# Two expert layers with attention: blocks ordered by token groups, part of the second attention inside the first block loop

**Profile.** How to read it: one execution, slowest core, us unless ns; L and a number is a source line. 1 busy time by engine, 2 the same in 40 slices (tenths; PEclk the granted TensorE clock), 3 DMA queues, 4 the chain that set the end, 5 groups by cost and what they waited for, 6 DMA issues and landing times.

```text
span 729.9 us, 15774 instructions
## 1 busy us (share of the span) xinstructions
PE 671.3 (92%) x5140; PEld 498.0 (68%) x5140; DVE 475.9 (65%) x1382; ACT 315.9 (43%) x665; POOL 382.7 (52%) x502
## 2 busy tenths in 40 slices
PE   7999999999998889999996999999999799999990
PEld 4565666666666578899975555655654499999990
DVE  3466787887887858897777777777666233333336
ACT  3344454454434232232322476656564354444440
POOL 5312275765657635667662367666655245445552
PEclk9899999999999869999998799999999899999996
DMA  7821101211200458888872000000001788877788
GB/s 175 249 41 10 9 20 31 33 26 26 30 28 28 105 162 250 276 274 255 251 229 59 5 26 30 28 21 23 31 29 45 217 258 264 272 234 231 227 256 242
DMA packets 102119, 91.34 MB, mean 125 GB/s; under 512 B 52952, under 2 KB 85848, under 8 KB 101720
## 3 DMA queue, kind: packets, MB, share of 16 engines
q1 hardware_dynamic: 86375, 68.80, 34.4%
q0 software_dynamic: 8640, 17.84, 7.0%
q10 hardware_dynamic: 7025, 3.70, 1.9%
HBM read 69.13 MB, written 22.72 MB: 126 GB/s over the span
## 4 chain that ended last, share of the span: by engine, by line
PE 68%; DVE 15%; DMA 4%; ACT 4%; issue 4%; SPq 3%; POOL 2%; POOLq 0%; DVEq 0%; ACTq 0%
PE pair L1377 38%; PE pair L1683 11%; PE pair L1380 8%; PE pair L1735 5%; DVE sm L1131 4%; DVE smax L1127 4%; DMA xr<-xs_sorted 2%; PE pair L1483 2%; PE pair L1498 2%; DVE bns L1077 1%; PE pair L1414 1%; PE pair L1418 1%; ACT L857 1%; DMA xeT_all<-in_ctxT 1%; DMA xa<-y_tok 1%
## 5 line engine op out<-in xcount | busy, mean ns | idle before, releaser
L634 POOL DMA_INDIRECT y_tok<-ysb,xr x142 | 137.2, 966 | 117.9 <-DVE ysb L1047 88.8
L561 POOL DMA_INDIRECT xs_sorted<-xa,slot_i x128 | 131.7, 1029 | 87.9 <-DVE slot_i L954 52.9
L1377 PE MATMUL pair<-xT,w_all 128*128 128x256 f32 (+1 forms) x640 | 140.1, 364 | 0.0
L1377 PEld LDWEIGHTS pair<-xT,w_all 128*128 128x128 f32 x640 | 110.7, 198 | 9.6
L1683 PEld LDWEIGHTS pair<-w_all,hT 128*128 128x128 f32 x852 | 106.7, 192 | 3.6 <-issue 0.4
L1683 PE MATMUL pair<-w_all,hT 128*128 128x128 f32 x852 | 108.4, 276 | 0.2 <-DVE hT L1034 0.2
L811 ACT ACTIVATE hT<-pair,w_all 128x256 f32<-128x256 f32 (+1 forms) x160 | 62.6, 448 | 75.6 <-PE pair L1377 74.7
L1026 DVE COPY xT<-pair 128x256 f32<-128x256 f32 (+1 forms) x80 | 31.5, 394 | 93.3 <-PE pair L1380 90.4
L1127 DVE TENSOR_REDUCE smax<-pair 128x8 f32<-128x616 f32 x64 | 50.4, 788 | 29.3 <-PE pair L1377 29.0
L1377 PE MATMUL pair<-xeT_all,w_sh 128*128 128x512 f32 x128 | 69.4, 624 | 0.0
L828 ACT ACTIVATE hS<-pair,w_sh 128x512 f32<-128x512 f32 x64 | 44.0, 688 | 55.9 <-PE pair L1377 55.1
(11 more groups left out here) (199 smaller groups left out, 1090.5 us busy)
## 6 DMA issues: line engine op xcount, KB each, us to landing
w_all<-in_w SPq DMA_DIRECT2D x40, 578.0 KB
w_all<-in_w SPq DMA_DIRECT2D x40, 450.0 KB
xa<-y_tok SPq DMA_DIRECT2D x32, 256.0 KB, 5.0
xr<-xs_sorted SPq DMA_DIRECT2D x62, 130.0 KB
y_tok<-ysb,xr POOLq DMA_INDIRECT x142
xs_sorted<-xa,slot_i POOLq DMA_INDIRECT x128, 2.4
out<-x_sb ACTq DMA_DIRECT2D x8, 256.0 KB, 3.2
xs_sorted<-in_pads SPq DMA_DIRECT2D x12, 130.0 KB, 4.2
```

The costliest lines, as they stand in the source:

```text
L561: g.indirect_dma_start(xs_dram[l], bass.IndirectOffsetOnAxis(ap=slot_i[:, i:i + 1], axis=0), xa[:, GT * c + j // TOPK, j % TOPK, :], None) ...
L634: g.indirect_dma_start(y_dram[l], bass.IndirectOffsetOnAxis(ap=xr[u % NXR][:, t, P:P + 1].bitcast(I32), axis=0), ysb[u % NYB][:, t, :], None)\
L1377: return mm(out_, l_, r_, start=True, stop=True)
```

**Old kernel.**

| | us |
|---|---|
| median of 3 runs (730.49 to 734.94) | 731.67 |
| span of the profiled execution | 729.9 |
| TensorE busy | 671.3 (92%) |
| VectorE busy | 475.9 (65%) |
| ScalarE busy | 315.9 (43%) |
| GpSimd busy | 382.7 (52%) |
| TensorE in the chain that ended last | 68% |

**Task.**

```python
x = x + L0_xattn(layernorm(x), ctx)   # softmax attention on 77 context rows, 16 heads
x = x + L0_ffn(layernorm(x))          # top 2 of 8 experts: (silu(x W1) * (x W2)) W3, hidden 256
x = x + L1_xattn(layernorm(x), ctx)   # linear attention: softmax(q) + softmax(q) (softmax(k)^T v) / norm
x = x + L1_ffn(layernorm(x))          # top 2 of 8 experts: gelu(x W1) W2, hidden 512,
                                      # plus the mean of 2 shared experts for every token
```

**Change tried.** The block list is computed anew: with expert and number of the block within it on the 128 partitions, counts per token group give the first group whose rows need a block, and matmuls with triangular masks put the blocks in that order; blocks that serve early groups come first. The results of groups 0 to 4 are read inside both block loops at fixed slots, group 5 in the second loop's end by a computed count; groups 0 to 3 of the second layer are added and stored inside the second loop. The context products and the second attention of group 0, with the start of group 1, run beside the blocks of the first loop. `keep_clock` is gone. In the first loop the multiplication of a block's results by the gates moves from VectorE to ScalarE. PSUM banks are shared differently, so the turned rows and the down products of the first loop use one bank each in turn.

```diff
+def slots_for(g):
+    bigs = min(NBIG, (GT * P * TOPK * (g + 1) + E * (BLK - 1)) // BLK)
+    return max(b for b, (kind, n) in enumerate(ORDER) if kind == "s" or n < bigs) + 1
+G_READ = 5
+G_STORED = 4
 # SyncE, block loop
+                    for g in range(G_READ):
+                        if u - u0 == slots_for(g) + 1:
+                            for k in range(NYB):
+                                sp.wait_ge(S(f"y_out{k}"), landed(u0 + slots_for(g), k))
+                            results(l, g)
+                    for g in range(G_STORED if l else 0):
+                        if u - u0 == slots_for(g) + 6:
+                            sp.wait_ge(S("combined"), NGRP + g + 1)
+                            stored_group(sp, g)
...
+                for g in range(G_READ + l, NGRP):
+                    results(l, g)
 # ScalarE
+                def gate_rows(u):
+                    act.wait_ge(S("y_sum"), u + 1)
+                    y, x = ysb[u % NYB], xr[u % NXR]
+                    for t in range(tiles_of(u)):
+                        last = s_.activation(y[:, t, :], y[:, t, :], ACT.Copy, scale=x[:, t, P + 1:P + 2])
+                    last.then_inc(S("y_ready"), 1)
+                def beside(u):
+                    if u == 28:
+                        norm_input(1, 0, xn4)
+                    if u == 29:
+                        turned("xnT_done1", xnT4, "xnT_ready1", turn_bank("input", 0), 0)
+                    if u == 31:
+                        exps_of_queries(0)
...
+                if l == 0:
+                    for u in range(NB + 2):
+                        beside(u)
+                        if u >= 2:
+                            gate_rows(u - 2)
+                        if u < NB:
+                            up(u)
 # VectorE
-            def block_list(l):
...
+            def list_classes(l): ...
+            def list_halves(l): ...
+            def list_slots(l): ...
+            def list_rows(l): ...
+                    if l == 1:
+                        dve.wait_ge(S("y_sum"), u + 1)
+                        v.tensor_tensor(y, y, xr[u % NXR][:, 0:n, P + 1:P + 2].to_broadcast([P, n, P]), ALU.mult)\
+                            .then_inc(S("y_ready"), 1)
+                def beside0(u):
+                    if u < 3 * NGRP:
+                        context_soft(*divmod(u, 3))
+                    if u >= 5 and u % 3 == 2 and live(u // 3 - 1):
+                        context_kept(u // 3 - 1)
+                    if u == 24:
+                        add_results(0)
+                    if u == 26:
+                        first_moments(0)
...
+                def beside1(u):
+                    for g in range(G_STORED):
+                        if u == slots_for(g) + 6:
+                            final_results(g)
 # TensorE
-            def keep_clock(n, b):
+            def list_order(l):
+                cv = list_bank(l)
+                pe.wait_ge(S("list_made"), 3 * l + 1)
+                one(cv[:, 2 * E:2 * E + NGRP], tri[:], class_[:])
...
+            def list_smalls(l): ...
+            def list_found(l): ...
                 def turn_x(u):
+                    if l == 0:
+                        after(pe, S("y_sum"), u - 3)
                 def down(u):
+                    if l == 0:
+                        pe.wait_ge(S("xT_ready"), min(u + 3, u1))
+                def beside(u):
+                    if u % 3 == 1 and live(u // 3 - 1):
+                        context_product(u // 3 - 1)
+                    if u == 28:
+                        input_turned(0)
+                    if u == 29:
+                        query(0)
+                    if u == 31:
+                        exps_turned(0)
+                    if u == 32:
+                        values(0)
+                    if u == 34:
+                        out_turned(0)
+                    if u == 35:
+                        project(0)
+                        input_turned(1)
+                    if u == 36:
+                        query(1)
+                    if u == 38:
+                        exps_turned(1)
+                        expert_turned(0)
...
-            for g in range(NGRP - 2):
-                if g == 2:
-                    keep_clock(3, 3)
-                context_product(g)
...
-                for u in range(NGRP + 2):
+                for u in range(1, NGRP + 2):
```

More of the change, by code:

```diff
@@ L56 @@
 AHEAD = NXR - 2
+NCL = P // E
 NYB = 4
@@ L89 @@
 K_REV = K_H4 + HG
[L90 to L95, removed]
+K_BASE = K_REV + E
+K_DOWN = K_BASE + E
+K_LEV = K_DOWN + P
+K_VAL = K_LEV + 1
+K_BIGS = K_VAL + 3
+K_SMALLS = K_BIGS + NB
+K_SPARE = K_SMALLS + NB
+K_AFTER = K_SPARE + NB
+K_N = K_AFTER + NB
 D_X = GT * 6 * 32
@@ L111, in constants @@
     e = np.arange(E)
[L112 to L120, removed]
+    c[:, K_REV:K_BASE] = E - e
+    c[:, K_BASE:K_DOWN] = PITCH * e
+    i = np.arange(P)
+    c[:, K_DOWN:K_LEV] = i[:, None] > i[None, :]
+    c[:, K_LEV] = BLK * (i // E)
+    c[:, K_VAL] = i % E
+    c[:, K_VAL + 1] = 2 * (i // E)
+    c[:, K_VAL + 2] = 2 * (i // E) + 1
+    for b, (kind, n) in enumerate(ORDER):
+        c[:, K_BIGS + b] = n + 1 if kind == "b" else -1
+        c[:, K_SMALLS + b] = NSMALL - n if kind == "s" else -1
+        if kind == "s" and n < DSMALL:
+            c[:, K_SPARE + b] = E * PITCH + P * n
+        if kind == "b" and n >= NBIG - DBIG:
+            c[:, K_SPARE + b] = E * PITCH + DSMALL * P + BLK * (n - NBIG + DBIG)
+        c[:, K_AFTER + b] = stored(NB + b + NYB)
     return c
@@ L131, with landed @@
 ORDER = slots_of_layer()
-NSTILL = max(b for b, (kind, _) in enumerate(ORDER) if kind == "s") + 1
-ISTILL = ORDER[NSTILL][1]
+NFRONT = next(b for b, (kind, _) in enumerate(ORDER) if kind == "b")
 def tiles_of(u):
     return 2 if ORDER[u % NB][0] == "b" else 1
[L141 to L148, removed]
 def stored(u):
     return 16 * sum(tiles_of(w) for w in range(u % NYB, u, NYB))
+def landed(n, k):
+    return 16 * sum(tiles_of(w) for w in range(k, n, NYB))
+def slots_for(g):
+    bigs = min(NBIG, (GT * P * TOPK * (g + 1) + E * (BLK - 1)) // BLK)
+    return max(b for b, (kind, n) in enumerate(ORDER) if kind == "s" or n < bigs) + 1
 def chunk_of(b):
@@ L283, in build @@
         csum = sb("csum", [P, NCH, P], BF16)
[L284 to L294, removed]
+        down_m = sb("down_m", [P, P], BF16)
+        vals = sb("vals", [P, 3], BF16)
+        left = sb("left", [P, NGRP])
+        big = sb("big", [P, 1])
+        odd = sb("odd", [P, 1])
+        needs = sb("needs", [P, NGRP + 1], BF16)
+        class_ = sb("class_", [P, NGRP], BF16)
+        order_ = sb("order_", [P, 2 * NGRP])
+        place = sb("place", [P, 1])
+        halved = sb("halved", [P, 1])
+        halves_ = sb("halves_", [P, 1], BF16)
+        small_ = sb("small_", [P, 1])
+        place1 = sb("place1", [P, 1])
+        place2 = sb("place2", [P, 1])
+        at1 = sb("at1", [P, NB], BF16)
+        at2 = sb("at2", [P, NB], BF16)
+        read_by = sb("read_by", [P, 1], BF16)
+        row_at = sb("row_at", [1, NB])
+        upto = sb("upto", [1, NB])
+        low = sb("low", [1, NYB])
+        low_i = sb("low_i", [1, NYB], I32)
+        e_i = sb("e_i", [1, 3, NB], I32)
         tail_i = sb("tail_i", [1, E], I32)
@@ L329, in build @@
         xn0, xnT0, oT0, xeT0 = lent[0][:, 0:512], lent[0][:, 512:1024], lent[1][:, 0:512], lent[1][:, 512:1024]
-        xn4, xnT4 = (hT[0][:, 2 * i:2 * i + 2, :].rearrange("p c n -> p (c n)") for i in range(2))
-        oT4 = hT[1][:, 0:2, :].rearrange("p c n -> p (c n)")
+        xn4, xnT4, oT4 = lent[0][:, 0:512], lent[0][:, 512:1024], lent[1][:, 0:512]
         qb4, e4, eT4, o4 = (w[:] for w in wide)
@@ L388, in rank_bank, with list_bank, nums, turn_bank @@
             return bank[6 + l]
+        def list_bank(l):
+            return bank[4 - l]
+        def nums(u):
+            return nums_[1 if u else 3]
+        def turn_bank(what, u):
+            if what == "exps" and u == 1:
+                return bank[7]
+            return bank[6 if u < (2 if what in ("input", "exps") else 1) else 0]
+        def line_bank(what, u):
+            return bank[7 if u < (2 if what == "query" else 0 if what == "logits" else 1) else 1]
+        def rows_bank(u):
+            return bank[6] if u >= NB else bank[4 + u % 2]
+        def down_bank(u):
+            return bank[4 + u % 2] if u >= NB else bank[4 + u % 2][:, BLK:2 * BLK]
         def chunk(w, c, n):
             return w[:, c * n:(c + 1) * n]
+        def stored_group(eng, g):
+            eng.dma_start(out[g * GT:(g + 1) * GT].rearrange("b s d -> s b d"), x_sb[:, g * GT:(g + 1) * GT, :])\
+                .then_inc(S("stored"), 16)
         @block.sync
@@ L465, in routed @@
                 u0, u1 = l * NB, (l + 1) * NB
-                first_real = next(u for u in range(u0, u1) if not may_be_spare(u))
                 sp.wait_ge(S("tails"), l + 1)
@@ L481, in routed, with results @@
                         block_rows(u + AHEAD)
```

(213 more changed lines are left out.)

429 lines of the change are left out of this document (169 added, 260 removed).

**Forecast.** TensorE was taken to bound the first block loop, busy 28.00 of 28.00 us. Terms: 731.7 - 17.5 (stretch) + 5 (stalls) + 1.5 (list) + 1 (end) = 721.7 us, predicted as 721.5, range 709 to 733.

**Outcome.** Run time went down by 1.6%.

The changed kernel takes 721.01 us (median of 4 runs, 719.58 to 721.37) where the kernel before took 731.32 us on the same chip: ratio 0.9841, 95% interval 0.9805 to 0.9876, so 10.3 us less. The profiled execution has a span of 719.0 us; before it was 729.9 us.

What follows compares the result with a forecast made beforehand.

Steps and rivals of the forecast that it cites:

- A stretch of 35 us behind the loop goes, and 17.5 us of real work in it are paid in the loop: Behind the first block loop, 35.0 us go and 17.5 us of real work move into the loop: gain 17.5 us.
- 5 us of new stalls in the loop: First loop: normalisation, table loads and gates on ScalarE, and VectorE's waits for result loads, stall TensorE: 5 us lost.
- The filler matmuls behind the loop simply go: Behind the first loop, 8.83 us of TensorE's 26.34 us busy are clock-keeping matmuls, which go without being paid elsewhere.
- The block list of the second expert layer comes 1.5 us later, for three exchanges between VectorE and TensorE: Before the second block loop, its list goes three times between VectorE and TensorE: 1.5 us lost.
- The end becomes 1 us longer: At the kernel's end, two groups need both results after the last block, four 256 KB loads instead of three: 1 us lost.
- VectorE's relief lies off the path: VectorE is freed of 30 us of work, which is not on the path and so brings no gain.
- More result loads cost little: More result loads share the DMA engines, but the first loop gets longer, so its DMA rate hardly rises.

**Why the prediction was right, and where a step of it missed.**

The main cause of the 10.3 us: the context products and the first pieces of the second attention no longer run one after another behind the first block loop, where TensorE waited for ScalarE and VectorE between them, but beside the blocks. From the last down product of the loop to the query product of group 2, 32.4 us went (44.95 to 12.52); behind that product both kernels take the same 141.6 us to the next expert counts. The loop grew by 19.5 us (106.4 to 125.9). The difference of 12.9 us is the gain, of which a later second block list took 4.2 us. With this work put back behind the loop, and with it the old PSUM banks and the filler matmuls, the kernel took 734.8 us, 0.5% more than the kernel before.

- *A stretch of 35 us behind the loop goes, and 17.5 us of real work in it are paid in the loop.* Right in mechanism, and mis-sized twice. What went was 32.4 us: 6.0 us in which TensorE idled, 8.8 us of filler and 17.6 us of real products. But some of these ran at half rate, as the granted clock of 0.85 (0.90 in the window that the prediction read) says. In the loop they cost 13.0 and 13.4 us of busy time in two kernels of the same work whose loops had no low clock behind a long wait: the changed kernel with its gates back on VectorE, and the one with the first addition of results and the second list both moved.
- *5 us of new stalls in the loop.* Too small for what the trace of the changed kernel shows, 4.5 us of waits and 3.0 us of low clock. The waits: 3.0 us in which VectorE stands ahead of the first load of results, and 1.9 us at the last block behind a table load of 1.28 us and additions, both of a kind that was named. The low clock was not named: four groups of matmuls behind the first wait took 6.8 us, where they took 3.8 us in two kernels with the same wait at full clock. Growth of the loop was forecast as 22.5 us and measured as 19.5, and the stretch behind it as 35 us less and measured as 32.4; these misses cancel, so that the net, 12.5 against 12.9 us, looks better than its terms.
- *The filler matmuls behind the loop simply go.* Their 8.8 us lay in the stretch that went, so the sum holds. But alone they were not removable time: taken from the kernel before, they made it 7 us slower, with a granted clock of 0.59 instead of 0.85 behind the loop. In the changed kernel and its variants the first loop runs at a mean clock of 0.96 to 0.99 without them. Whether filler would still help in what is left behind its loop (12.5 to 16.0 us) was not tested.
- *The block list of the second expert layer comes 1.5 us later, for three exchanges between VectorE and TensorE.* This term was the most mis-sized: 4.2 us. The third exchange stood behind half steps of the shared experts in TensorE's program order, 6.1 us after its operands were ready. With it placed six half steps earlier, the stretch from the expert counts to the first pair of merged down products took 33.3 us; before it was 33.7 us and with the change 37.9 us.
- *The end becomes 1 us longer.* It went the other way: 1.3 us shorter. One more load waits for the last block, but four stores instead of eight are left for the end. No run isolated this, but the end takes 19.1 to 19.8 us in the six kernels with the new end and 20.4 and 20.5 us in the two with the old.
- *VectorE's relief lies off the path.* Right, though it was 13.2 us and not 30: with the gates back on VectorE the kernel took 722.1 us.
- *More result loads cost little.* Right as bandwidth: the first loop moved 226 GB/s instead of 240 and waited 1.1 us for its rows instead of 2.3; the second ran at a DMA share of 0.85 with TensorE never idle.

So that 721.5 us came close to 721.0 us is in part luck: besides the misses in the first two terms, the list (2.7 us too small) and the end (2.3 us too large) nearly cancel.

What stays open: with the list's step six half steps earlier and VectorE's first addition of results one block later the kernel took 716.5 us, 0.979 of the kernel before. The loop and the list's stretch were 7.3 us shorter together, and 3.4 us of them came back as a low clock behind the loop. The first loop and the stretch behind it together took 138.4, 138.3 and 138.8 us in the three kernels with the early addition and 137.4 and 138.0 us in the two with the later one, wherever the low clock fell. So the later addition gained little, and why the clock fell where it did was not tested. The 0.8 us ahead of the first loop are within the spread of the eight traces, in which the loop's first up product starts between 261.9 and 266.3 us.

**What to carry to other kernels.**

Work that hangs on a chain of engines gains when it is moved beside a loop that TensorE fills. The gain is the old stretch less the moved work at full clock, not less its busy time there, and less the new waits. Price an exchange between engines by where its instruction stands in the other engine's program order, not by its length. Here filler matmuls in a stretch with gaps could not be dropped while the gaps stayed. And before a repair is counted, add the stretch behind it to the one that got shorter: a loop that was 4.5 us shorter left 1.0 us once the stretch behind it was added.

**What the runs showed of the hardware.**

The clock's cost was the surprise. The kernel before without its eight filler matmuls (8.8 us of busy time) was about 7 us slower: the mean granted clock of a stretch of 50 us was 0.59, and eight matmul instructions of a projection took 2.07 instead of 1.16 us. In the first loop of the changed kernel a wait of 3.0 us was followed by matmuls at half rate (2.04 instead of 1.05 us for eight down-product instructions). The same wait, 2.92 and 2.94 us long, was followed by matmuls at full rate (1.13 us) in the kernel with only the list's step moved and in the one with the gates back on VectorE, so the length of the wait alone did not decide it.

The clock behind the first loop also differed among kernels that have the same instructions there, 1.00, 0.88 and 0.68, which is 12.5, 14.2 and 16.0 us for one stretch. All of them had the same wait of 1.92 us ahead of it. Differences of this size hide single effects of 4 us in medians of four runs.
